# Adding the two channel halves of the squares on GpSimd before the variance products of four layer norms

### Which function is being tuned?

```python
def _ln_c(v, eps=1e-6):                      # over the channel axis
    m = jnp.mean(v, axis=1, keepdims=True)
    s = jnp.var(v, axis=1, keepdims=True)
    return (v - m) / jnp.sqrt(s + eps)

def _ln_t(v, eps=1e-5):                      # the same on tokens x channels
    m = jnp.mean(v, axis=-1, keepdims=True)
    s = jnp.var(v, axis=-1, keepdims=True)
    return (v - m) / jnp.sqrt(s + eps)
...
t = t + _L0_ffn_ref(_ln_t(t), ...)           # ln_ffn; inside, out = _layer_norm(out + x, gamma, beta): ln_out
x = x + _L1_conv_ref(_ln_c(x), ...)          # ln_conv
t = t + _L1_ffn_ref(_ln_t(t), ...)           # ln_graph
```

### Which lines change?

GpSimd gets a second instruction per chunk, which adds the two channel halves of the squares into a new tile of 128 x 512. The variance of a tile of 128 tokens is then one product on that sum, where it was two products accumulated, one for each half. The wait that keeps a pair of buffers from being overwritten moves with the tiles: the squares wait for the sums of two chunks earlier, the sums for the variances of two chunks earlier.

```diff
         sq = m.sb("x_squared", [P, 2, KC, CH])
+        total = m.sb("square_sums", [P, 2, CH])
...
             def variance(n):
-                pe.wait_ge(squared, n + 1)
+                pe.wait_ge(added, n + 1)
                 if n >= 2:
                     pe.wait_ge(sd_ready, n - 1)
                 for t in range(TILES):
-                    for k in range(KC):
-                        mm = nc.tensor.matmul(var_ps[:, n % 2, t:t + 1], sq[:, n % 2, k, t * P:(t + 1) * P],
-                                              ones_mean[:, 0:1], start=k == 0, stop=k == KC - 1, skip_group_check=True)
+                    mm = nc.tensor.matmul(var_ps[:, n % 2, t:t + 1], total[:, n % 2, t * P:(t + 1) * P],
+                                          ones_mean[:, 0:1], start=True, stop=True, skip_group_check=True)
                 mm.then_inc(var_ready, 1)
...
             for n in range(NCH):
                 pool.wait_ge(centred, n + 1)
                 if n >= 2:
+                    pool.wait_ge(added, n - 1)
+                pool.tensor_tensor(sq[:, n % 2], xc[:, n % 4], xc[:, n % 4], ALU.mult).then_inc(squared, 1)
+                if n >= 2:
                     pool.wait_ge(var_ready, n - 1)
-                pool.tensor_tensor(sq[:, n % 2], xc[:, n % 4], xc[:, n % 4], ALU.mult).then_inc(squared, 1)
+                pool.wait_ge(squared, n + 1)
+                pool.tensor_tensor(total[:, n % 2], sq[:, n % 2, 0], sq[:, n % 2, 1], ALU.add).then_inc(added, 1)
```

More of the change, by code:

```diff
@@ L746, in layer_norm_stage @@
         r_ps = m.ps("rstd_ps", [P, 2, CH])
-        eps_ready, mean_ready, centred, squared, var_ready, sd_ready, rstd_ready, spread, normed, loaded, scaled_ready = (
-            m.sem(q, 0) for q in ("eps_ready", "mean_ready", "centred", "squared", "var_ready", "sd_ready", "rstd_ready",
+        eps_ready, mean_ready, centred, squared, added, var_ready, sd_ready, rstd_ready, spread, normed, loaded, scaled_ready = (
+            m.sem(q, 0) for q in ("eps_ready", "mean_ready", "centred", "squared", "added", "var_ready", "sd_ready", "rstd_ready",
                                   "spread", "normed", "loaded", "scaled_ready"))
```

### Where does the old version spend its time?

One profiled execution on the slowest core, in us unless ns is written; L12 is line 12 of the kernel. 1 busy time (PEld: TensorE's weight loads), 2 busy tenths in 40 slices (PEclk: granted clock), 3 DMA queues, 4 the chain that ended last, 5 costly groups with the idle time before them and its releaser, 6 DMA issues. The chain is left out here.

```text
span 2815.6 us, 38771 instructions
## 1 busy us (share of the span) xinstructions
PE 2517.6 (89%) x14444; PEld 1227.8 (44%) x14444; DVE 1873.1 (67%) x3073; ACT 1410.6 (50%) x1575; POOL 263.9 (9%) x248
## 2 busy tenths in 40 slices
PE   6995999999999999999885999787764997999998
PEld 4662222222222222222252555464542775666666
DVE  3664888888888888888646999464643664434663
ACT  2444999999999999999501111103300221223211
POOL 2220000000000000000020000031023212522000
PEclk9897999999999999999987999898976999999999
DMA  1113000000010000000103110000021000100000
GB/s 56 45 52 112 9 8 8 9 8 9 23 53 9 9 8 9 8 8 1 64 0 106 45 45 15 1 1 5 1 69 9 4 2 4 4 2 3 8 23 30
DMA packets 55105, 62.40 MB, mean 22 GB/s; under 512 B 19234, under 2 KB 45090, under 8 KB 54434
## 3 DMA queue, kind: packets, MB, share of 16 engines
q1 hardware_dynamic: 50594, 59.23, 6.6%
q0 software_dynamic: 4352, 1.06, 0.9%
HBM read 42.99 MB, written 17.27 MB: 21 GB/s over the span
## 5 line engine op out<-in xcount | busy, mean ns | idle before, releaser
L607 ACT ACTIVATE program_residual<-attention_s_ps,attention_neg_bound 128x1024 f32<-128x1024 f32 x684 | 712.9, 1117 | 37.2 <-PE attention_s_ps L525 20.6
L525 PE MATMUL attention_s_ps<-attention_q_stack,k_stacks 128*128 128x512 f16 x2048 | 521.2, 383 | 32.4 <-DMA attention_q_stack<-qk_scratch 24.0
L525 PEld LDWEIGHTS attention_s_ps<-attention_q_stack,k_stacks 128*128 128x128 f16 x2048 | 158.6, 98 | 515.1 <-ACT program_residual L607 242.6
L607 ACT ACTIVATE attention_probs<-attention_s_ps,attention_neg_bound 128x1024 f32<-128x1024 f32 x340 | 357.0, 1117 | 18.0 <-PE attention_s_ps L525 9.6
L537 PE MATMUL attention_o_ps<-program_residual,v_all 128*32 128x512 f32 x2736 | 328.9, 598 | 0.0
L631 DVE TENSOR_TENSOR attention_quad_sums<-attention_half_sums 128x1024 f32<-128x1024 f32 x256 | 313.6, 1225 | 8.8
L624 DVE TENSOR_TENSOR attention_half_sums<-program_residual 128x1024 f32<-128x1024 f32 x172 | 204.4, 1220 | 50.6 <-ACT program_residual L607 50.6
L624 DVE TENSOR_TENSOR attention_half_sums<-attention_probs,program_residual 128x1024 f32<-128x1024 f32 x172 | 204.4, 1219 | 42.9 <-ACT program_residual L607 42.9
L624 DVE TENSOR_TENSOR attention_half_sums<-program_residual,attention_probs 128x1024 f32<-128x1024 f32 x168 | 199.6, 1219 | 42.2 <-ACT attention_probs L607 42.2
L537 PE MATMUL attention_o_ps<-attention_probs,v_all 128*32 128x512 f32 x1360 | 163.5, 598 | 0.0
L2545 PE MATMUL dense_hidden_ps<-graph_normed,experts_w_sb 128*128 128x512 f32 x320 | 153.6, 605 | 9.3 <-ACT dense_hidden L2571 8.0
(11 more groups left out here) (447 smaller groups left out, 3317.2 us busy)
## 6 DMA issues: line engine op xcount, KB each, us to landing
k_stacks<-qk_scratch SPq DMA_DIRECT2D x64, 128.0 KB, 2.9
attention_q_stack<-qk_scratch SPq DMA_DIRECT2D x64, 128.0 KB, 2.9
expert_raw<-in_edges SPq DMA_DIRECT2D x16, 512.0 KB, 5.0
qkv_x_in<-in_x SPq DMA_DIRECT2D x8, 512.0 KB, 4.5
qk_scratch<-qkv_k_parts SPq DMA_DIRECT2D x32, 128.0 KB, 2.0
program_residual<-in_x SPq DMA_DIRECT2D x1, 4096.0 KB, 12.9
keys_scratch<-expert_key_chunk SPq DMA_DIRECT2D x8, 512.0 KB, 3.0
experts_w_sb<-in_ew SPq DMA_DIRECT2D x2, 2048.0 KB, 11.6
```

The costliest lines, as they stand in the source:

```text
L525: mm = nc.tensor.matmul(s_ps[:, n % AHEAD, i], kst[:, j, t * P:(t + 1) * P], qst[:, G % 2, j], start=True, stop=True)
L607: nc.scalar.activation(slot(n), s_ps[:, n % AHEAD], ACT.Exp, bias=nbias[:, h:h + 1], scale=1.0 / (QS * KS)).then_inc(exp_done, 1)
```

### How fast was the old version?

| | |
|---|---|
| device time, median of 3 runs (lowest to highest) | 2826.51 us (2822.1 to 2842.78) |
| the profiled execution: its time, and its span | 2817.49 us, 2815.6 us |
| busy in the span: PE, DVE, ACT, POOL | 2517.6, 1873.1, 1410.6, 263.9 us |
| window of ln_ffn, 1430 to 1478 us: PE busy, POOL busy, granted clock | 43.53 us, 15.11 us, 0.82 |
| window of ln_out, 1812 to 1858 us | 39.37 us, 15.11 us, 0.88 |
| window of ln_conv, 1863 to 1903 us | 36.62 us, 15.11 us, 0.95 |
| window of ln_graph, 2041 to 2084 us | 40.27 us, 15.15 us, 0.88 |

### Did it help?

About level: a run takes 0.32% more time than it did.

The changed kernel takes 2836.93 us as the median of 20 runs (2831.5 to 2842.51), against 2827.75 us in 20 runs of the kernel before (2814.17 to 2842.78). The ratio is 1.0032 with a 95% interval of 1.0020 to 1.0045: 9 us slower, where 5 us faster was forecast.

A forecast was written before the change was run, and what follows sets the result against it. TensorE was taken to set the turn in ln_conv, ln_ffn and ln_graph. About 1.7 us gained in each, with ln_out unchanged or 0.5 us worse, put the sum some 5 us off 2826.5: 2821 us, range 2811 to 2833.

The forecast's parts named there:

- TensorE set the turn of 4.40 us: In ln_conv, ln_ffn and ln_graph: variance 1.68, spread 0.97 and mean 1.75 us fill the turn, with no idle time.
- the halved variance products: In ln_conv, ln_ffn and ln_graph: 0.84 us off TensorE in each turn, leaving 3.56 us of work.
- the chain from a mean to its variance closes over two turns: In the three stages: sum ready 4.45 us after a mean, so the turn becomes (3.56 + 4.45) / 2 = 4.0 us.
- the 0.45 forecast: In the three stages: TensorE waits for GpSimd about 0.45 us in each turn.
- The size of the add: On GpSimd, between squares and variance: half of 1.89 us, some 0.95, plus about 0.1 for the handover.
- The gain of 0.4 us a turn: In steady turns of the three stages: 0.4 us gained and not 0.84; 2 us a stage over five or six turns.
- the strongest way to a slower kernel: New idle gaps lower the granted clock: about 65 us over 24 turns, 2890 us in all; given little, slower by over 1% 0.03.
- The late first sums: At the start of each of the three stages: filling costs about 0.5 us, given back by the last chunk's shorter variance.
- no change, or 0.5 us worse: In ln_out, where the variance already waits for the squares: the loop gains 0.84 us and pays 1.05 over two turns.

### Why was the prediction wrong?

**The main cause.** The change made the program 0.32% slower (9 us) because TensorE, which had no idle time in the steady turns, now waits for the sums, and the granted clock then falls to its lower level in every other steady turn of ln_ffn, ln_conv and ln_graph. A pair of turns there takes 10.1 us, where it was 8.8; a smaller part of the loss lies at the ends of these stages. With the change in these three stages alone the kernel was 0.40% slower (0.15 to 0.65), with the change in ln_out alone 0.01% (-0.24 to +0.27). With products that nobody reads put into the waits of the steady turns, those went back to 4.40 us each, and the loss was 0.23% (0.08 to 0.38). With the variance products halved but no add and almost no wait (the second half of the squares is left out, so the values are wrong), the steady turns kept the full clock and the kernel was 0.88% faster.

**What held.** TensorE set the turn of 4.40 us in the three stages without gamma and beta (the plain ones). The forecast took 0.84 us from it for the halved variance products: without the add the turn was 3.53 us, against the 3.56 of the sum. It also said that the chain from a mean to its variance closes over two turns, so that the turn becomes half the sum of TensorE's work and the chain. Where the clock held, the waits of two successive turns were 0.61 and 0.31 us, 0.46 on average, against the 0.45 forecast.

**The size of the add.** It was put at 0.95 us, half of the squares of twice the size, plus 0.1 for the handover. It took 1.26 us, and began 0.14 to 0.15 us after the squares. With the 0.36 us more on the chain, half the sum of 3.56 and 4.81 is 4.2 us; stages in which the clock held had turns of 4.08 and 4.38 us, mean 4.23. The gain of 0.4 us a turn was 0.17 us even at its best. Half the size is not half the time: a square of 512 elements, in the attention's first stage, took 1.04 us in the trace of before. The add also reads two different operands where the square reads one twice. The Trainium skill, in "GPSIMD Engine Reference", Elementwise — side-by-side cycle accounting, puts a two-input instruction of GpSimd at about 2.6 cycles an element at 1.2 GHz; by that an estimate for 512 elements is 1.11 us ahead of any fixed cost, and the measured 1.26 us fits that better than the 0.95 did. The squares do not bear the rate out: for 1024 elements it would give 2.2 us, and they took 1.89.

**The clock.** This is the step that turned the sign. The forecast named the fall of the clock as the strongest way to a slower kernel, gave it little chance on the ground that TensorE stays near 90% busy, and priced it as a clock that is low in every turn, 65 us in all. TensorE did stay about 88% busy over a pair of turns, but that did not keep the clock up. And a clock that is low for about one mean of every second turn is enough. In the turn that waits, TensorE stands idle for 1.15 to 1.20 us, and some 1 to 2 us later the clock is low; the mean then takes up to 3.54 us for 1.88, the next turn has no wait, and the clock comes back. At the full clock a pair would take 8.46 us; it took 10.1. Over five steady turns this is 0.67 us a turn more than before, about 3 us a stage, instead of 0.8 us less. The average busy share hid it.

The wait is needed for this fall and does not bring it alone. Once products filled the waits, and with no add to wait for, no steady turn was slow. But with each stage of the changed kernel run five times in a row, two stages had waits of 1.17 to 1.19 us in every other turn at a granted clock of 1.00 throughout, and their pairs took 8.46 us. They also show that a turn with a long wait and a turn with none can follow each other without any slow mean between them.

The Trainium skill says in "TensorE: Matmul & The Clock Gate", What's actually happening, that the throttled state is the default and that activity releases it. The trace of the changed kernel agrees where ln_conv and ln_graph begin, after the wait between two stages: a granted clock of 0.50 over their first 5 us. ln_ffn began at 1.00 and had its slow turns after that.

**The ends of the stages.** The late first sums were expected to be paid back by the shorter variance of the last chunk. They were not. From the start of the last squares to the end of ln_conv the kernel before took 8.7 us, the changed one 10.1; in ln_graph it was 8.7 and 10.0, in ln_ffn 8.1 and 10.1. The last variance of ln_graph before the change, and after it:

```profile
2077.16 2.10 PE L787 MATMUL ln_graph_var_ps<-program_ones_mean,ln_graph_x_squared 128*128 128x1 f32 x16 [0.61 <-POOL ln_graph_x_squared L808]
```

```profile
2102.33 1.87 PE L787 MATMUL ln_graph_var_ps<-program_ones_mean,ln_graph_square_sums 128*128 128x1 f32 x8 [2.90 <-POOL ln_graph_square_sums L812]
```

It waits 2.90 us where it waited 0.61, and its 8 instructions then took 1.87 us, where 16 had taken 2.10. These 4.7 us are most of what was left (some 6 us) when the waits of the steady turns had been filled; there the ends took 9.8 to 10.1 us too. This is no fixed price of the add, though. With each stage run five times in a row, the ends of the plain stages took 7.7 to 10.3 us before the change and 8.7 to 10.1 after it, 9.3 on average in both.

**The sum over the parts.** In the traces with one execution of each stage, six plain stages with the sums and six with the old function, the last four turns were 2.7 us longer with the sums, the end 1.7 us longer, and the first three turns 0.7 us shorter, as the halved variance also shortens turns at the lower clock. Three stages make 11 us of that, as much as the 0.40% of the kernel with the sums in these three stages alone. It is a sum of few draws: with the old function alone, single stages differ by 6.6 us in their first three turns.

**ln_out.** The forecast of "no change, or 0.5 us worse" is neither confirmed nor refuted by the time (7 us faster to 8 us slower with the sums in ln_out alone), and its reasons were wrong. The steady turns, 4.40 to 4.47 us before, took mostly 5.3 to 5.7, because VectorE's instructions with both tensor operands in SBUF and GpSimd's instructions hold each other up: a pair of them took mostly 2.4 to 2.9 us beside the squares and the add, also where nobody read the sums, and 1.41 in the kernel before. VectorE's instructions with one operand in PSUM kept their 1.41 us (scaling, a pair) and 1.22 us (centring). The Trainium skill states this in "SBUF — State Buffer", Who interferes with whom: an instruction of VectorE with two inputs in SBUF contends with one of GpSimd that reads SBUF; the trace agrees. The start of the stage gave some of the loss back: turns there had taken up to 8.6 us at the lower clock and now took 5.5 to 6.9, with half the variance products in them.

**What stays open.** The uneven pattern came in six of six plain stages of the real program and in 7 of 15 repeats. The traces narrow this down: all six, and all seven, came after slow turns at the start of the stage, and the four repeats that had none there kept even turns at the full clock. But two repeats with slow turns at their start and the same waits kept the full clock too, and no run here varied the start alone. What decides in such a stage stays open. The pattern's price in the median is known only together with the ends of the stages, from 0.40% without filler and 0.23% with it, two ratios whose intervals overlap. And in the trace of the kernel with the sums in the three plain stages alone, ln_out took 57.7 us and not the 51.3 of before, though its function is the same, so one trace does not say how much of that kernel's loss lies there.

### What carries over to other kernels?

Where TensorE sets the pace with no idle time, an engine that takes work from it must not lengthen the chain to its next product beyond the work that is left: price the wait, and then the clock behind the wait, turn by turn and not by the busy share. Taking products away in three stages was worth 0.88% here, in a kernel that leaves half of the squares out; taking them away by an add that made TensorE wait cost 0.32%. A low share of idle time is no proof that the clock holds, and a wait is no proof that it falls. Before giving GpSimd work beside VectorE, look up which of VectorE's instructions have both tensor operands in SBUF, and take the add's duration from a row with the same shape and the same kind of operands.

### What did the runs show of the hardware?

- The granted clock can swing with a period of two turns, in a loop whose TensorE is busy about 88% of the time: 0.51 for the mean that followed a wait of 1.2 us by some 2 us, then 1.00. With waits of 0.61 and 0.31 us in successive turns it stayed full. With waits of 1.17 to 1.19 us in every other turn it stayed full in two stages and fell in thirteen.
- A stage whose steady turns are the same to 0.01 us took 41.0 to 47.5 us in one trace (ln_conv of the kernel before, five times), by its slow turns at the start and by its end (7.7 to 10.2 us from the start of the last squares). One trace of each kernel gave 18.7 us for a difference of 9.
- GpSimd: the square of 128x512 took 1.04 us, the add of two tiles of the same size 1.26 us, the square of 128x1024 1.89 us.
- VectorE and GpSimd, both with operands in SBUF alone: 1.41 us became up to 2.89 us for VectorE's pair, and 1.26 became up to 1.75 us for the add.
